# Weight chunks moved between the stages of a one-core decoder layer, with the splits and group loads around them

### Which function is being tuned?

```python
q, k, v = x @ wq.T, x @ wk.T, x @ wv.T                # 32, 8 and 8 heads of 128
s = where(j <= i and i - j < 64, q @ k.T / sqrt(128), -inf)
x = layernorm(x + (softmax(s) @ v) @ wo.T)
Wg, Wu, Wd = (NF4_CODE[codes] * absmax for gate, up, down)   # 1792 x 512 each (Wd 512 x 1792)
x = layernorm(x + (silu(x @ Wg.T) * (x @ Wu.T)) @ Wd.T)
```

### What does the change do?

Eleven chunks are expanded beside the values and the products ahead, 14 in woven steps (every fourth one), and 59 in the feed-forward, spread over its first 22 steps (2 or 3 a step; the third stands behind the hidden split). To make room, the raw x tiles have one buffer in place of two and are loaded and split later. The third result of a round is copied by ScalarE instead of VectorE, and in the products ahead a sum is taken one product earlier. The splits of the output weights' last two heads and of the first queries stand earlier in the lists, the first scores come two products earlier, and the load of a feed-forward group is issued at the second token block instead of the third.

```diff
-MID_STEPS = [n_ for n_ in range(2, STEPS) if busy(n_) and n_ % 4 != 3 and not min(SWITCH_STEPS) <= n_ <= max(SWITCH_STEPS) + 1]
-MID = len(MID_STEPS)
-PER_STEP = 2
-assert CHUNKS - MID <= PER_STEP * (FFN_STEPS - 5)
+V_CHUNK = {j_: f_ for f_, j_ in enumerate((3, 5, 7, 9, 11, 13, 15))}
+R_CHUNK = {p_: len(V_CHUNK) + f_ for f_, p_ in enumerate((4, 11, 18, 25))}
+FIRST_CHUNKS = len(V_CHUNK) + len(R_CHUNK)
+MID_STEPS = [n_ for n_ in range(2, STEPS) if busy(n_) and n_ % 4 == 2 and not min(SWITCH_STEPS) <= n_ <= max(SWITCH_STEPS) + 1]
+MID_CHUNK = {n_: FIRST_CHUNKS + f_ for f_, n_ in enumerate(MID_STEPS)}
+MID = FIRST_CHUNKS + len(MID_STEPS)
+LATE_STEPS = 22

 def ffn_chunks(s):
-    return range(min(CHUNKS, MID + PER_STEP * s), min(CHUNKS, MID + PER_STEP * (s + 1)))
+    first, end = (MID + (CHUNKS - MID) * min(n, LATE_STEPS) // LATE_STEPS for n in (s, s + 1))
+    return range(first, end)

 X_SPLIT_AT = {2: [(0, 0), (0, 1), (0, 2)], 3: [(0, 3), (0, 4), (0, 5), (0, 6)],
-              4: [(1, 0), (1, 1), (1, 2)], 5: [(1, 3), (1, 4), (1, 5), (1, 6)]}
+              6: [(1, 0), (1, 1), (1, 2)], 7: [(1, 3), (1, 4), (1, 5), (1, 6)]}
...
-                x_raw = sb("x_raw", [P, 2, 2, 2, 512], F32, st)
-                x_tmp = sb("x_tmp", [P, 2, 3, 512], F32, st)
+                x_raw = sb("x_raw", [P, 2, 2, 512], F32, st)
+                x_tmp = sb("x_tmp", [P, 3, 512], F32, st)
...
# SyncE, feed-forward
-                if tb == 2 and mg + 1 < MG:
+                if tb == 1 and mg + 1 < MG:
+                    last = ffn_chunks(s)[-1] if ffn_chunks(s) else CHUNKS - 1
+                    if last == GC // CW * (mg + 2) - 1:
+                        park(last)
                     load_ffn(mg + 1)
...
# TensorE
             for p in range(AHEAD):
                 product(p)
-            scores(0, 0)
+                if p == AHEAD - 2:
+                    scores(0, 0)
...
# ScalarE, after a product
+                if slot == 5:
+                    if r > 0:
+                        act.wait_ge(c_stored[C21], 16 * r)
+                    copy(c_sb[:, C21, :], W_BANK["a"]).then_inc(c21_done, 1)
...
# ScalarE, values and products ahead
                 take_v(2 * j)
...
+                if j in V_CHUNK:
+                    pair_values(V_CHUNK[j], 0, 8)
+                    pack(V_CHUNK[j] + 1)
                 take_v(2 * j + 1)
...
+                if p in R_CHUNK:
+                    pair_values(R_CHUNK[p], 0, 4)
+                if p - 1 in R_CHUNK:
+                    pair_values(R_CHUNK[p - 1], 4, 8)
+                    pack(R_CHUNK[p - 1] + 1)
+                if p == SLOTS * rounds_of(0) + 6:
+                    split_qk(0)
             split_qk(1)
...
# ScalarE and GpSimd, woven steps (GpSimd's like this)
+                if n < STEPS and b == 1 and gq > 0:
+                    split_wo(gq, 2)
+                    split_wo(gq, 3)
                 if n + 2 < STEPS:
                     split_qk(n + 2)
                 placed(3)
...
-                if n < STEPS and b == 1 and gq > 0:
-                    split_wo(gq, 2)
-                    split_wo(gq, 3)
...
# ScalarE, feed-forward, behind the copies of the hidden tiles
+                    for f in chunks[2:]:
+                        pair_values(f, 0, 8)
+                        if f + 1 < CHUNKS:
+                            pack(f + 1)
...
# VectorE, after a product
-                if slot == 5:
+                if slot == (4 if p < AHEAD else 5):
                     combine(r, C22, 0, 3)
-                    if r > 0:
-                        dve.wait_ge(c_stored[C21], 16 * r)
-                    nc.vector.tensor_copy(c_sb[:, C21, :], W_BANK["a"]).then_inc(c21_done, 1)
...
# VectorE, feed-forward, ahead of the sums of the step before
+                    for f in chunks[2:]:
+                        if f + 1 < CHUNKS:
+                            take_bits(f + 1)
+                        merge(f)
```

More of the change, by code:

```diff
@@ L167, in decoder_layer @@
             w_tmp = sb("w_tmp", [P, 2, 256], F32, st_p)
+            mid = expansion("_mid", st_p, 1, 1, 1, 1, 1)
+            xs = mid["pair"][0][:, :, :].rearrange("p (s a) c -> p s (a c)", s=2)
             with ExitStack() as st:
+                x_raw = sb("x_raw", [P, 2, 2, 512], F32, st)
+                x_tmp = sb("x_tmp", [P, 3, 512], F32, st)
                 v_stage = sb("v_stage", [P, 3, HQ, 2, P], F32R, st)
-                x_raw = sb("x_raw", [P, 2, 2, 2, 512], F32, st)
-                x_tmp = sb("x_tmp", [P, 2, 3, 512], F32, st)
                 xv = sb("xv", [P, 3, 2, KT, P], F32R, st)
@@ L189, in decoder_layer @@
                 o_parts = sb("o_parts", [P, 2, HQ, N], F32R, st)
-                mid = expansion("_mid", st, 1, 1, 1, 1, 1)
-                xs = mid["pair"][0][:, :, :].rearrange("p (s a) c -> p s (a c)", s=2)
         with ExitStack() as st:
@@ L198, in decoder_layer @@
             ffn_w = [sb("ffn_w0", [P, 2, 6, 512], F32R, st)]
+            hid_f = sb("hid_f", [P, 2, 512], F32, st)
             silu_g = sb("silu_g", [P, 2, 512], F32, st)
-            hid_f = sb("hid_f", [P, 2, 512], F32, st)
             xp.append(sb("x_parts1", [P, 2, KT, T // 2], F32R, st))
@@ L220, in decoder_layer @@
         wv_loaded = [sem(f"wv_loaded{n}") for n in range(2 * KT)]
-        x_loaded = [sem("x_loaded0"), sem("x_loaded1")]
+        x_loaded = sem("x_loaded")
         xt_stored, xs_loaded = [sem("xt_stored0"), sem("xt_stored1")], [sem("xs_loaded0"), sem("xs_loaded1")]
@@ L302, in x_blocks @@
         def x_blocks(e):
-            return [x_raw[:, e % 2, k, t, :] for k in range(2) for t in range(2)]
+            return [x_raw[:, k, t, :] for k in range(2) for t in range(2)]
         def x_sums(e):
-            return x_tmp[:, e % 2, 0, :], x_tmp[:, e % 2, 1, :], x_blocks(e)[1], x_tmp[:, e % 2, 2, :]
+            return x_tmp[:, 0, :], x_tmp[:, 1, :], x_blocks(e)[1], x_tmp[:, 2, :]
         def x_factor(e, slot):
@@ L347, in load_x @@
                 half, kk = divmod(e, 2)
-                if e >= 2:
-                    sp.wait_ge(xc_lo, SLOTS * (e - 1))
-                sp.dma_start(x_raw[:, e % 2, :, :, :].rearrange("p k t n -> p k (t n)"),
+                if e in (1, 2):
+                    sp.wait_ge(xc_lo, SLOTS * e)
+                if e == 3:
+                    sp.wait_ge(xt_stored[0], 64)
+                sp.dma_start(x_raw[:, :, :, :].rearrange("p k t n -> p k (t n)"),
                              xT.rearrange("p (k a) n -> p a k n", a=2)[:, kk, :, half * 1024:(half + 1) * 1024]
-                             ).then_inc(x_loaded[e % 2], 16)
+                             ).then_inc(x_loaded, 16)
             def store_t(e):
@@ L402, in late_chunk, with stored_for_load @@
                     load_absmax(f + 2)
-                if f > MID:
+                if f > MID and not stored_for_load(f - 1):
                     park(f - 1)
+            def stored_for_load(f):
+                return any(len(ffn_chunks(s)) and ffn_chunks(s)[-1] == f == GC // CW * (s // TB + 2) - 1
+                           for s in range(1, FFN_STEPS, TB))
             def store_quad(r, quad):
@@ L417, in load_xs @@
                 if slot == 0:
-                    sp.wait_ge(w_split_ready, sum(n < min(SWITCH_STEPS) for n in MID_STEPS))
+                    sp.wait_ge(w_split_ready, FIRST_CHUNKS + sum(n < min(SWITCH_STEPS) for n in MID_STEPS))
                 what = X_SECOND[slot]
@@ L514, in _ @@
             load_x(0)
-            load_x(1)
+            load_codes(0)
             load_w(0)
             load_w(1)
+            load_absmax(0)
             for j in range(TT):
@@ L522, in _ @@
                     store_v(2 * j - 1)
[L523 to L526, removed]
+                if j in (4, 8, 12):
+                    load_x(j // 4)
                 if j == 10:
                     store_t(2)
-                if j == 12:
+                if j == 14:
                     store_t(3)
@@ L536, in _ @@
                 store_v(2 * j)
+                if j in V_CHUNK:
+                    mid_chunk(V_CHUNK[j])
             store_v(2 * TT - 1)
@@ L545, in _ @@
                     load_wo(0, 0)
-                    load_codes(0)
-                    load_absmax(0)
                 after(p)
-                if p == 14:
+                if p in R_CHUNK:
+                    mid_chunk(R_CHUNK[p])
+                if p == 15:
                     load_wo(0, 1)
@@ L555, in _ @@
                     sp.wait_ge(xc_lo, 2 * SLOTS)
-                    load_qk(0)
                     for n in range(3):
                         sp.wait_ge(v_stored[n], 16 * len(range(n, 2 * TT, 3)))
+                    load_qk(0)
                     load_v(0)
-                if p == SLOTS * rounds_of(0) + 5:
+                if p == SLOTS * rounds_of(0) + 6:
                     load_qk(1)
@@ L568, in _ @@
                         if n in MID_STEPS:
-                            mid_chunk(MID_STEPS.index(n))
+                            mid_chunk(MID_CHUNK[n])
```

(82 more changed lines are left out.)

### What did one profiled run look like?

The page is one execution under the profiler, slowest core; times in us unless marked ns, Lnnn a source line. Parts: engine busy times, 40 slices in busy tenths (PEclk is TensorE's granted clock), DMA queues, the critical chain, the costliest instruction groups (busy, mean ns, idle before and its releaser), DMA issues.

```text
span 1762.2 us, 25828 instructions
## 1 busy us (share of the span) xinstructions
PE 1621.5 (92%) x7792; PEld 1344.2 (76%) x7792; DVE 1239.1 (70%) x2771; ACT 981.2 (56%) x2912; POOL 1046.1 (59%) x1038
## 2 busy tenths in 40 slices
PE   8987999998998998989999899899999999999997
PEld 6866877787786877867778678777787787787885
DVE  6423786887788778788788778776875666566535
ACT  5334666665766666566667566665554354444322
POOL 3336676877776768677687777755054545354414
PEclk9998999999999999999999999999999999999998
DMA  8965454554455545465455445445123323413202
GB/s 303 335 201 173 147 171 130 167 161 138 148 152 177 187 154 168 134 223 182 139 173 158 132 142 152 142 143 193 42 80 112 120 72 127 133 62 135 102 9 96
DMA packets 169562, 260.52 MB, mean 148 GB/s; under 512 B 15056, under 2 KB 131920, under 8 KB 169424
## 3 DMA queue, kind: packets, MB, share of 16 engines
q1 hardware_dynamic: 169424, 258.86, 45.8%
HBM read 169.67 MB, written 89.13 MB: 147 GB/s over the span
## 4 chain that ended last, share of the span: by engine, by line
PE 58%; DVE 15%; POOL 8%; issue 6%; ACT 6%; DMA 5%; SPq 1%; DVEq 0%; POOLq 0%; ACTq 0%
PE ps L781 15%; PE ps L646 14%; PE ps L706 13%; PE ps L800 5%; DVE pair_value_mid L1126 5%; PE ps L626 4%; PE ps L694 3%; DMA ffn_w<-ffn_parts 3%; POOL q_parts L1345 2%; DVE probs L1141 2%; PE ps L661 2%; ACT probs L920 2%; DVE probs L1136 2%; ACT pair_value_mid L893 2%; DVE pt_parts L1052 1%
## 5 line engine op out<-in xcount | busy, mean ns | idle before, releaser
L646 PE MATMUL ps<-xc,wc 128*128 128x512 f32 x1680 | 459.3, 412 | 53.2 <-DVE c_sb L1055 43.6
L706 PE MATMUL ps<-wo_parts,o_parts 128*128 128x512 f32 x1536 | 387.1, 403 | 31.1 <-POOL wo_parts L1345 31.1
L646 PEld LDWEIGHTS ps<-xc,wc 128*128 128x128 f32 x1680 | 309.0, 196 | 120.9 <-issue 36.8
L706 PEld LDWEIGHTS ps<-wo_parts,o_parts 128*128 128x128 f32 x1536 | 295.4, 195 | 105.4 <-POOL wo_parts L1345 43.4
L781 PE MATMUL ps<-x_parts,ffn_w 128*128 128x512 f32 x1344 | 318.5, 397 | 17.2 <-DMA ffn_w<-ffn_parts 17.2
L781 PEld LDWEIGHTS ps<-x_parts,ffn_w 128*128 128x128 f32 x1344 | 257.8, 192 | 73.6 <-DMA ffn_w<-ffn_parts 19.4
L1345 POOL TENSOR_TENSOR hid<-hid_f,hid 128x512 fp32r<-128x512 f32 x56 | 100.9, 1821 | 296.0 <-ACT hid L811 296.0
L1345 POOL TENSOR_TENSOR probs<-probs,row_inv 128x512 f32<-128x512 f32 x128 | 136.0, 1063 | 186.4 <-DVE row_inv L1152 185.8
L920 ACT ACTIVATE probs<-probs,neg_max 128x128 f32<-128x128 f32 x512 | 198.8, 396 | 50.5 <-DVE neg_max L1146 49.8
L1055 DVE TENSOR_TENSOR acc<-ps,acc 128x512 f32<-128x512 f32 x240 | 158.8, 682 | 72.9 <-PE ps L706 64.0
L1345 POOL TENSOR_TENSOR q_parts<-qk_raw,q_parts 128x512 fp32r<-128x512 f32 x128 | 176.9, 1403 | 0.0
(11 more groups left out here) (81 smaller groups left out, 2742.1 us busy)
## 6 DMA issues: line engine op xcount, KB each, us to landing
qk_scr<-c_sb SPq DMA_DIRECT2D x160, 256.0 KB, 2.8
qk_raw<-qk_scr SPq DMA_DIRECT2D x64, 640.0 KB, 4.9
v_parts<-v_scr SPq DMA_DIRECT2D x192, 128.0 KB, 2.6
ffn_w<-ffn_parts SPq DMA_DIRECT2D x21, 1024.0 KB, 8.6
w_raw<-w_units SPq DMA_DIRECT2D x40, 512.0 KB, 4.7
v_scr<-v_stage SPq DMA_DIRECT2D x32, 512.0 KB, 4.3
wo_raw<-w_o SPq DMA_DIRECT2D x32, 512.0 KB, 4.6
ffn_parts<-w_split_late SPq DMA_DIRECT2D x45, 256.0 KB, 2.7
```

The source lines that it names most:

```text
L646: mm = nc.tensor.matmul(to, wc[:, slot, s, k, :], xc[:, slot, m, k, :], start=(slot in (0, 1, 3) and k == 0 and n == 0), stop=(k == 1 and ...
L706: mm = nc.tensor.matmul(Y[tt], o_parts[:, s, h, tt * P:(tt + 1) * P], wo_parts[:, (HQ * gq + h) % WO_RING, m, :], start=(h == 0 and k == 0 ...
```

### What were the times without the change?

| what | value |
|---|---|
| time, median of 3 runs | 1,761.12 us (1,761.0 to 1,763.43) |
| the profiled execution's own time; its span | 1,764.3 us; 1,762.2 us |
| busy: TensorE, VectorE, GpSimd, ScalarE | 1,621.5, 1,239.1, 1,046.1, 981.2 us |
| chain that ended last | TensorE 58%, VectorE 15%, GpSimd 8%, ScalarE 6%, DMA 5% |
| 0 to 130 us (values, first rounds): TensorE, VectorE, ScalarE, GpSimd busy; DMA share | 114.7, 58.3, 53.6, 43.2 us; 0.82 |
| 400 to 600 us (woven steps): the same | 180.7, 160.8, 129.6, 147.6 us; 0.51 |
| 1,280 to 1,500 us (feed-forward): the same | 209.6, 141.6, 98.5, 107.9 us; 0.31 |
| TensorE's waits before 245 us, for ScalarE's copy s_sb, VectorE's sum c_sb and GpSimd's q_parts | 7.5, 5.7 and 3.3 us |

### Faster or slower?

Change in run time: +1.0%.

The changed kernel takes 1,778.81 us (median of 4 runs, 1,775.86 to 1,782.81), against 1,761.06 us for the kernel before: ratio 1.0101, 95% interval 1.0076 to 1.0125. It is about 1% slower, where a gain of 45 us had been forecast. Here is the page of the profile after: the span, each engine's busy time, and the granted TensorE clock in 40 slices.

The account below looks back on a forecast made before the run. TensorE was taken to bound the kernel, busy for 1,621.5 of 1,762.2 us, its work unchanged. The terms -24 -26 -6 -14 +25 gave -45 us: forecast 1,716 us, range 1,690 to 1,745.

Parts of the forecast that it names:

- Woven steps: Attention steps with 14 chunks left: TensorE's waits for VectorE's sums and GpSimd's output-weight splits shrink, 24 and 26 us saved.
- the earlier splits of the output weights: Woven attention steps: splits go ahead of GpSimd's work for the next step, ending most of a 31.1 us wait; 26 us saved.
- VectorE's sums: Woven attention steps: with 14 chunks left, about 14/39 of TensorE's 37.9 us wait for c_sb stays; 24 us saved.
- Start: Values and products ahead: about 8 of 16.5 us of waits go, eleven new chunks give back perhaps 2; 6 us saved.
- Products ahead: Stage between values and woven steps; no forecast of its own, counted in the 6 us saved at the start.
- Feed-forward: Feed-forward steps: earlier group load saves 14 us, a third chunk in 15 of 22 steps adds 25 us.
- the earlier load of a group: Feed-forward: the group load, issued a step earlier, should end most of its wait; 14 us saved.
- the third chunk: Feed-forward: it waits for a pair-value buffer, delaying the down products 1 to 3 us in each of 15 steps; 25 us added.
- The strongest way to a slower kernel: Feed-forward VectorE- and ScalarE-bound, 4.5 us in each of 15 steps; woven steps give back 40 us; about 1,799 us; slower 0.06.

### Why was the prediction wrong?

It forecast 1,716 us, a gain of 45; the kernel became 1% slower, 1,778.8 us. The main cause is the place of the added chunks in the engines' lists of work, which the forecast did not follow far enough. The step that failed most is the start of the kernel: the values and the products ahead, where eleven chunks were added, were to win 6 us and lost 48.5. The feed-forward was to lose 11 us and lost 37.2, because its third chunk in a step stands behind GpSimd's hidden split: its pair values waited for a buffer until GpSimd, busy with that split (the low parts of the hidden tiles), had scaled the first chunk. The woven steps won 72.8 us instead of 50.

That it is in the main the order, and not the amount of work, reorderings alone show. With the first chunk's scaling alone put ahead of the hidden split, the changed kernel took 1,735.8 us (ratio 0.9836 to the kernel before, 0.9801 to 0.9872), so that one place in a list decided between slower and faster. With the work at the start reordered too, it took 1,711.5 us.

Point by point:

- **Woven steps, forecast -50 us (-26 for the earlier splits of the output weights, -24 for VectorE's sums): the first term right, the second wrong.** The stage became 72.8 us shorter. The wait for the output weights' splits went from 31.1 us to nothing. The wait for VectorE's sums, which was to shrink with the number of chunks, fell only from 39.4 to 35.1 us, although VectorE was busy there for 131 us less; what holds it up stays open. In place of that term, TensorE's waits for the attention outputs (o_parts) fell from 8.2 to 0.6 us, and its matmuls became faster by 28 us, which the forecast left out: it held TensorE's busy time to be constant. That the total came out above the forecast is luck in part. The rows of the woven steps show the busy time and the clock. They give the stretch, its length, the busy times of PE, PEld, DVE, ACT and POOL, then the granted clock, the DMA share and GB/s. After the change:

```profile
211.00:1218.00 1007.00, 965.68 (x5070) 819.21 (x5069) 719.38 (x2072) 659.55 (x2041) 674.02 (x697) 0.99 0.50 157
```

  Before it:

```profile
162.60:1242.00 1079.40, 993.68 (x5066) 831.08 (x5067) 849.96 (x2207) 705.32 (x2229) 766.76 (x769) 0.96 0.51 160
```

  The same matmuls (5,066 and 5,070 records) were busy for 965.7 us at a granted clock of 0.99, against 993.7 us at 0.96; idle time fell by 44 us. With the splits alone put back to their old place, the stage was 20 us longer and the kernel took 1,794.3 us. So the larger part of the gain came from the rest of the change; that it was the fewer chunks was not tested alone.

- **Start, forecast -6 us: wrong by 54.5 us, the step that failed.** The forecast called the engines there half idle and priced eleven chunks at 2 us. The values alone, seven of the eleven chunks, lost 33.5 us. Busy shares were the wrong measure, for two reasons. First, each engine works its list in order: ScalarE stopped twice for each chunk, on GpSimd's scaling of the chunk before (20.8 us in 6 waits) and on codes that were requested late (25.9 us in 7 waits), and the values' copies stood behind both. With the codes requested earlier and the merge in its own token tile, at the same work, the stage ended at 116.5 us instead of 132.2 and the kernel took 1,760.5 us. Second, the transfers had little room: between 15 and 99 us the kernel before moved 333 GB/s at a DMA share of 0.93. The same number of bytes as the seven chunks' transfers, added to the kernel before with nothing else, were moved at the same 333 GB/s, ended its values at 108.0 us instead of 98.7 and made it 0.8% slower. These extra bytes went from memory to memory, which may weigh more than a chunk's own transfers. The lists give 15.7 of the 33.5 us and this run 9.3; the other 8.5 us stay open. The table that the forecast rested on gave the share as 0.82 over 130 us, an average over the values and a stage with little traffic. The Trainium skill ("DMA: Bandwidth & Descriptors", Specifications) gives a limit of about 358 GB/s for one core's memory; the 333 GB/s here lie under it, and no run here reached it.

- **Products ahead, part of the same -6 us: wrong.** They grew by 15.0 us. Four merges of 3.8 us, each with 1.0 us of bits behind it, stood ahead of the sum that frees TensorE's accumulator (20.6 us of waits in five). With each merge and its scaling put one product later, the stage was 9.7 us shorter, and the kernel took 1,771.1 us; the other 5.3 us stay open.

- **Feed-forward, forecast +11 us (-14 for the earlier load of a group, +25 for the third chunk): the first term right, the second too small.** The load's wait of 17.2 us went entirely. The third chunk cost 46.4 us of waits in 14 instances, and some 8 us of slower matmuls came with them (470.3 us busy against 462.0). Together that is the 37.2 us by which the stage grew. The chain of the third chunk, from the scaling of the first to the sum, ran about as worked out: 8.9 us, where the forecast's own durations add up to 9.1 to 11.0 (it wrote 0.4 us more). What failed is the start of that chain. The forecast took it from one step of the kernel before, in which the hidden split begins 1.3 us ahead of the gate and up products. Where it began so (1.1 to 1.3 us ahead) after the change too, and TensorE waited at all, it waited 0.7 to 0.9 us (five waits, 3.8 us in all), less than the 1 to 3 us that were put down. In the three steps with the longest waits, of 8.1 to 8.3 us, the split begins some 6 us after those products, because the codes of a chunk were requested right behind the load of a group and reached ScalarE late; two more, of 4.6 and 4.0 us, follow a step with such a delay. These five make up 33 of the 46.4 us. So the load that was moved forward now delays the codes in the steps that can least bear it. This is read from the trace: no run put the load alone back to its old place.

- **The strongest way to a slower kernel** was put at 1,799 us, with VectorE and ScalarE full in three-chunk steps and the woven gain lost. The kernel did become slower, but not in this way: the woven gain stayed, and with the first chunk scaled earlier the feed-forward took 488.1 us, 4.1 us less than before the change, with 14 more chunks in it.

The stages add up: +33.5 +15.0 -72.8 +37.2 = +12.9 us, the difference of the two spans. With the three places mended together, two at the start and one in the feed-forward, the kernel took 1,711.5 us (ratio 0.9695, 0.9668 to 0.9721). That this is near the forecast of 1,716 us is luck: the start still lost 23.5 us where 6 were to be won, and the woven steps won 70.0 where 50 were forecast.

### What carries over to other kernels?

Work that is moved to an engine with idle time is not free there: write down what stands behind it in that engine's list, and follow each of its waits (the single buffer, the load that feeds the next piece, the consumer that frees the buffer) once around the loop. Do so for the worst step and not only for one that begins in time: here five waits behind late codes cost more than the other nine. Take busy shares from the stage itself, the DMA share too, and not from a stretch that averages it with another. Where the added work must stay, look first for a release that can move up in another engine's list, as GpSimd's scaling could.

### What did the runs show of the hardware?

Idle time of TensorE cost more than its own length, because the matmuls behind it ran slowly. In the changed kernel's products ahead, behind 19.05 us of idle time, six matmuls took 2.90 us (from 132.77 us on) at a granted clock of 0.50, the lower of the two levels (1.2 GHz of 2.4). Those behind a wait of 4.33 us ran as slowly (from 155.68 us on):

```profile
132.80:135.60 2.80, 2.80 (x6) 1.76 (x6) 2.63 (x5) 0.44 (x2) 0.16 (x1) 0.50 0.74 227
155.70:158.60 2.90, 2.90 (x7) 2.32 (x8) 1.03 (x2) 0.00 (x0) 1.62 (x2) 0.50 0.54 181
```

Six matmuls take about 1.4 us when TensorE has been busy (12 in 2.88 us). The Trainium skill ("TensorE: Matmul & The Clock Gate", Part 1) has the clock halved after idleness and given back by activity; these rows agree. The woven steps show the other side: with 44 us of idle time gone, the same matmuls were busy for 28 us less.
